# Self-attention: turning x by fp32 transposes of a copy instead of two split products with the identity

## What was changed

GpSimd no longer splits x into a high part (a rounding copy to the fp32r type) and a low part (a subtraction). It makes one plain fp32 copy of the batch, and one semaphore count takes the place of two. TensorE no longer adds two products with the identity for each block of 128 x 128 (8 instructions a batch) but issues one fp32 transpose for each (4 a batch). In the start, GpSimd copies batches 0 and 1 before it fills two rows of `stack`, where it had split batch 0 alone.

```diff
-        x_s = sb("t_x_split", [P, BODY, 2, C, D], F32R)
+        x_c = sb("t_x_copy", [P, BODY, C, D])
...
-            def split(g, n):
-                j, src = n % BODY, batch_of(g, n).rearrange("p a c d -> p (a c) d")
+            def rows_copy(g, n):
                 wait_apart(pool, xt_hi, g, n - BODY)
-                pool.tensor_copy(x_s[:, j, 0], src).then_inc(x_hi.sem, 1)
-                wait_apart(pool, x_hi, g, n)
-                pool.tensor_tensor(x_s[:, j, 1], src, f(x_s[:, j, 0]), ALU.subtract).then_inc(x_lo.sem, 1)
+                pool.tensor_copy(x_c[:, n % BODY], batch_of(g, n).rearrange("p a c d -> p (a c) d")).then_inc(x_in.sem, 1)
 
             def start():
-                credit(pool, x_hi, x_lo, norm.summed)
+                credit(pool, x_in, norm.summed)
                 norm.start_pool(pool)
-                split(0, 0)
-                wait_apart(pool, x_lo, 0, 0)
+                rows_copy(0, 0)
+                rows_copy(0, 1)
+                wait_apart(pool, x_in, 0, 1)
                 pool.memset(f(stack[96:98, :, :, 1]), -1.0).then_inc(filled, 1)
                 pool.wait_ge(filled, 2)
-                split(0, 1)
-                split(0, 2)
+                rows_copy(0, 2)
...
             def turn_x(g, n, before=2):
-                wait(pe, x_lo, g, n)
+                wait(pe, x_in, g, n)
                 wait(pe, v_done, g, n - before)
                 wait(pe, qk_lo, g, 2 * (n - 1) + 1)
                 for c in range(C):
-                    for part in range(2):
-                        last = pe.matmul(ps[:, M, c * P:(c + 1) * P], x_s[:, n % BODY, part, c], ident_r[:],
-                                         start=part == 0, stop=part == 1)
+                    last = pe.transpose(ps[:, M, c * P:(c + 1) * P], x_c[:, n % BODY, c], ident[:])
                 last.then_inc(xt_ready.sem, 1)
```

More of the change, by code:

```diff
@@ L1541, in self_attention @@
         S, T, O, M, R = 0, 2, 4, 6, 7
-        x_hi, x_lo, xt_ready, xt_hi, xt_lo = (count(n, BODY) for n in ("x_hi", "x_lo", "xt_ready", "xt_hi", "xt_lo"))
+        x_in, xt_ready, xt_hi, xt_lo = (count(n, BODY) for n in ("x_in", "xt_ready", "xt_hi", "xt_lo"))
         qk_ready, qk_hi, qk_lo = (count(n, 2 * BODY) for n in ("qk_ready", "qk_hi", "qk_lo"))
@@ L1637, in slot @@
                     norm.pool_root(pool, g, n)
-                for what, n in slots_of_batch(t, ((1, 3, split),)):
+                for what, n in slots_of_batch(t, ((1, 3, rows_copy),)):
                     if inside(n, TILES):
```

## The program it belongs to

```python
def _L3_gnn_ref(h, W, adj):                      # h is x: 16 x 512 x 128
    B, N, IN_DIM, OUT_DIM, H = (2, 2048, 128, 128, 4)
    HEAD_DIM = OUT_DIM // H
    Bn, Nn, _ = h.shape
    qkv = h @ W                                  # needs x with its 128 features on the partitions
    qkv = qkv.reshape(Bn, Nn, 3, H, HEAD_DIM).transpose(2, 0, 3, 1, 4)
    q, k, v = (qkv[0], qkv[1], qkv[2])
    mask = jnp.where(adj == 0, -jnp.inf, 0.0)
    scores = jnp.einsum('bhid,bhjd->bhij', q, k) / np.sqrt(HEAD_DIM) + mask
    attn = jax.nn.softmax(scores, axis=-1)
    out = jnp.einsum('bhij,bhjd->bhid', attn, v)
    return out.transpose(0, 2, 1, 3).reshape(Bn, Nn, OUT_DIM)
...
x = _layernorm(x + _L3_gnn_ref(x, L3_gnn_W, adj), axis=-1)
```

## Baseline

| what | value |
|---|---|
| median of 3 runs | 1560.01 us |
| the profiled execution, its own time | 1561.45 us |
| span in the profile | 1559.7 us |
| TensorE busy with matmuls | 1394.7 us (89%) |
| VectorE busy | 893.7 us (57%) |
| ScalarE busy | 579.9 us (37%) |
| GpSimd busy | 284.6 us (18%) |
| mean granted TensorE clock | 0.939 of full speed |

### Its profile

One profiled execution on the slowest core, in us unless ns is written; L12 is line 12 of the kernel. 1 busy time (PEld: TensorE's weight loads), 2 busy tenths in 40 slices (PEclk: granted clock), 3 DMA queues, 4 the chain that ended last, 5 costly groups with the idle time before them and its releaser, 6 DMA issues. The chain is left out here.

```text
span 1559.7 us, 25850 instructions
## 1 busy us (share of the span) xinstructions
PE 1394.7 (89%) x8157; PEld 1236.1 (79%) x8157; DVE 893.7 (57%) x2585; ACT 579.9 (37%) x1079; POOL 284.6 (18%) x334
## 2 busy tenths in 40 slices
PE   5799999995979979979988387778999999999997
PEld 3688888894858959959968376666999999999997
DVE  6723433434466766766767754874555565555553
ACT  2211112020255355455466133213444444444442
POOL 0044243313010120120100321451111111211001
PEclk9899999998799989989989588779999999999998
DMA  6010000001000000000000300004222232222210
GB/s 173 0 32 24 7 20 13 13 0 64 23 1 1 1 0 0 0 0 0 0 1 1 103 1 0 1 0 102 57 60 58 57 69 62 57 64 61 66 35 14
DMA packets 39353, 48.45 MB, mean 31 GB/s; under 512 B 5494, under 2 KB 23420, under 8 KB 39036
## 3 DMA queue, kind: packets, MB, share of 16 engines
q1 hardware_dynamic: 39292, 47.69, 12.2%
HBM read 18.31 MB, written 4.19 MB: 14 GB/s over the span
## 5 line engine op out<-in xcount | busy, mean ns | idle before, releaser
L1823 PEld LDWEIGHTS t_banks<-t_v,t_prob 128*128 128x128 f32 x2048 | 269.8, 193 | 21.9
L1710 DVE CUSTOM_DVE_ANT_0 t_masked<-t_banks,t_mask 128x512 f32<-128x512 f32 x256 | 176.2, 690 | 136.5 <-PE t_banks L1793 136.5
L1823 PE MATMUL t_banks<-t_v,t_prob 128*128 128x33 f32 x2048 | 250.8, 267 | 0.0
L1649 ACT ACTIVATE t_prob<-t_banks 128x512 f32<-128x512 f32 x256 | 153.1, 598 | 187.1 <-PE t_banks L1812 186.9
L876 ACT ACTIVATE d_gates<-d_banks,d_gate_bias 128x256 f32<-128x256 f32 (+2 forms) x312 | 158.7, 566 | 26.1 <-PE d_banks L98 22.3
L96 PE MATMUL d_banks<-d_h_split,d_wih_split 128*128 128x256 f32 (+2 forms) x312 | 105.4, 338 | 23.3 <-DVE d_h_split L927 18.6
L1810 PE MATMUL t_banks<-t_stack 98*128 98x512 f32 x256 | 116.9, 457 | 0.3 <-ACT t_stack L1676 0.3
L134 POOL TENSOR_SCALAR ln_var_eps<-ln_mean_var 128x4 f32<-128x4 f32 x48 | 13.0, 271 | 512.6 <-DVE ln_mean_var L126 512.6
L97 PE MATMUL d_banks<-d_h_split,d_wih_split 128*128 128x256 f32 (+2 forms) x312 | 103.4, 332 | 0.0
L98 PE MATMUL d_banks<-d_h_split,d_wih_split 128*128 128x256 f32 (+2 forms) x312 | 103.4, 331 | 0.0
L1793 PE MATMUL t_banks<-t_stack 96*128 96x512 f32 x256 | 101.4, 398 | 0.0
(11 more groups left out here) (351 smaller groups left out, 3386.7 us busy)
## 6 DMA issues: line engine op xcount, KB each, us to landing
t_stack<-t_qk SPq DMA_DIRECT2D x192, 128.0 KB, 2.4
x_all<-in_x SPq DMA_DIRECT2D x16, 256.0 KB, 5.4
xt<-in_xT SPq DMA_DIRECT2D x16, 256.0 KB, 2.7
out<-x_all SPq DMA_DIRECT2D x16, 256.0 KB, 2.3
s_adjt<-in_adjT SPq DMA_DIRECT2D x1, 1024.0 KB, 5.7
s_adj<-in_adj SPq DMA_DIRECT2D x1, 1024.0 KB, 7.9
d_at<-in_adjT SPq DMA_DIRECT2D x1, 1024.0 KB, 5.2
d_wih<-in_WihT SPq DMA_DIRECT2D x1, 1024.0 KB, 5.2
```

Source lines behind the costliest of these rows:

```text
L1649: act.activation(prob[:, m % 4, c], ps[:, T + t % 2], ACT.Exp, scale=-1.0).then_inc(exp_done.sem, 1)
L1710: dve.tensor_tensor_reduce(masked[:, t % 2], ps[:, S + t % 2], mask[:, c], 1.0, -BIG, ALU.add, ALU.min, low[:, m % 4, c:c + 1]).then_inc(m ...
L1823: last = pe.matmul(ps[:, O + m % 2, q * (DH + 1):(q + 1) * (DH + 1)], prob[:, m % 4, c, q * P:(q + 1) * P], v_w[:, j, c, h], start=c == 0, ...
```

## Measured

New time over old: 0.9948, so faster.

The changed kernel takes 1550.86 us (median of 14 runs, 1547.49 to 1553.45) against 1558.2 us for the kernel before (14 runs, 1552.61 to 1561.21). The ratio is 0.9948 with a 95% interval of 0.9938 to 0.9957, so 8.1 us less (1558.2 x 0.0052), between 6.7 and 9.7 us. The ratio on record is not the quotient of the two medians: these differ by 7.3 us, inside the same interval.

The account below looks back on a forecast made before the run. TensorE was taken to bound the self-attention: eight products' 0.89 us less four transposes' 0.40 to 0.48 us saves 0.41 to 0.49 us a batch, 6.6 to 7.8 us over 16. With 7.0 us taken: 1553.0 us, between 1549.5 and 1557.5.

Parts of the forecast that it names:

- Time taken from TensorE should come off nearly whole: In the self-attention, TensorE is busy 399.27 of 400 us, so time saved in its stream shortens the kernel almost fully.
- reserve for single waits in the shortened slot: In the shortened slot, single waits on VectorE or ScalarE may eat a little of the saving; no size given.
- GpSimd's saved pass is worth nothing: In the self-attention, GpSimd, busy 51.54 of 400 us, drops one of two passes over a batch, for no gain.
- The price of a transpose: On TensorE at full clock, one fp32 transpose costs 0.10 us if spacing scales with the clock, cautiously 0.12 us.
- The rival, that the 0.20 us would not shrink: Four transposes on TensorE cost 0.80 us, saving 1.4 us, no visible difference; chance of within 0.2%: 0.09.
- the cautious 0.12 us for a transpose: Upper bound per transpose on TensorE, a little over a 128 x 128 weight load and its product; four cost 0.48 us.
- some tenths: In the start, where three batches are turned and others wait for the result, possibly some tenths of a us more saved.
- The way to a slower kernel: Transposes on TensorE do not overlap, 421 ns each: 1.68 us a batch, 12.6 us more, 1572.6 us; chance of slower 0.04.

## Afterwards

### Why the prediction was right

Forecast were 1553.0 us, 7.0 us less than 1560.0 us, between 1549.5 and 1557.5 us. Measured were 1550.86 us, 8.1 us less than the kernel before in the same comparison (ratio 0.9948, interval 0.9938 to 0.9957). Of the 2.1 us by which the time came out under the forecast, 1.8 us are the kernel before, whose median went from 1560.0 us over 3 runs to 1558.2 us over 14. The mechanism was the forecast one.

- **The main cause.** TensorE's stream fills the self-attention, and turning a batch of x (once in 16 slots) puts four load-and-matmul pairs of 128 x 128 on it instead of eight. The turn shrank from 0.89 to 0.47 us, and the period, the time from one turn to the next, from 29.96 to 29.48 us. That is 0.49 us a batch in the slots (359.56 against 353.72 us for twelve periods, divided by 12); taken for all 16 batches it makes 7.8 us. With the transposes written as ordinary fp32 products, which the chip carries out as two pairs each, the turn took 0.89 us again and the kernel 1557.8 us against 1557.92 us: no gain.
- **"Time taken from TensorE should come off nearly whole"** held. TensorE was busy for 399.27 of 400 us before and for 400.00 of 400 us after, and no new wait appeared. The forecast's reserve for single waits in the shortened slot wasn't needed.
- **"GpSimd's saved pass is worth nothing"** held. With a second pass of 20.5 us in all put back on GpSimd, and the turn made to wait for it, the kernel took 1550.84 us with the same period of 29.47 us.
- **The price of a transpose** was the open term: 0.10 to 0.12 us, from sixteen transposes 0.20 us apart at 1.2 GHz, taken to scale with the clock. It nearly did: issued twice, each further transpose cost 0.11 us at 2.4 GHz. The rival, that the 0.20 us would not shrink and only 1.4 us be saved in all, is out: four would then have needed 0.80 us where they took 0.47. The page "Perfetto Trace Analysis" of the Trainium skill, section Transposes, asks for the transpose operation instead of a standard matmul; the trace agrees, with one pair recorded for a transpose and two for a standard fp32 product.
- **Where the sum was a little low.** The prediction took 0.41 to 0.49 us a batch, 6.6 to 7.8 us, and then 7.0 us, near the low end. The measured 0.49 us is the top of that band. The term that was a little too high is the cautious 0.12 us for a transpose: the four took 0.47 us by themselves, but they also began 0.93 us instead of 1.01 us after the first of the loads ahead of them, which counts them at 0.40 us net (0.89 - 0.49). A sum over the turn's own stretch misses that edge; one over the period holds it.
- **The start** was named as "some tenths" more. With the transposes in the start alone the kernel was 2.3 us faster (0.9 to 3.6), where three batches at 0.49 us make 1.5 us, and with them in the slots alone 6.9 us (5.0 to 8.7), where thirteen make 6.4 us. The rest is inside the intervals, and no cause beyond the turns is shown for it; the clock's draw may have a part, since more runs of the kernel with the start alone changed had a high mean clock (0.944 or more in 5 of 12, against 5 of 23).
- **The way to a slower kernel**, that each transpose holds the array for its recorded 421 ns (1572.6 us), did not happen. The recorded duration at full clock is 273 ns, and eight in a row started within 0.91 us: successive ones overlap.

The transposes did not cost the clock in the slots: it was granted at 1.00 from 1080 to 1480 us in the kernel with four a batch and in the one that issued each twice, eight a batch. The page "TensorE: Matmul & The Clock Gate" of the Trainium skill, section Part 4: PE-mode transpose, says that the full clock doesn't engage for the transpose mode; for a few transposes among products, as here, the trace does not bear that out. A long stretch of transposes alone wasn't tried: the sixteen of the earlier stage did run at 0.50, but TensorE had been idle for 7.9 us before them, so they can't tell.

### What to carry to other kernels

Where TensorE's stream sets the time, count the load-and-matmul pairs that it really carries out, from the recorded counts and not from the written lines: an fp32 transpose of 128 x 128 is one pair, a split product over high and low parts is two, and so is an ordinary fp32 product. Price them by the spacing of their starts and not by their recorded durations, and read the gain from the period of the loop, which holds the edges too and is free of what the clock does elsewhere. An engine with slack, here GpSimd, can keep or lose a pass at no visible change in the time.

### What was not expected of the hardware

- An ordinary fp32 product appears as two loads and two matmuls (64 written, 128 recorded) and costs 0.22 us at 128 x 128, the same as two fp32r products. The page "FP8 and Floating Point Precision" of the Trainium skill, section TensorE Precision Notes, speaks of 4 passes for true fp32; the profile shows two records for each, and whether each holds two passes can't be seen here.
- The first of a group of transposes gets going sooner: 0.93 us after the first load of the output products ahead of it, against 1.01 us for fp32r products and 1.02 us for ordinary fp32 ones. Its load is recorded with a median of 140 ns against 192 ns. Why wasn't tried.
- After the same 2.7 us of idle time TensorE was granted 0.58 of full speed on average over the next 12 us in the profiled execution of the kernel before and 1.00 in that of the changed one. Over the whole start, the 45 identical filler products kept it busy for 16.2 us in the one and 12.65 us in the other. Two single profiles can so differ by some 4 us in a part that the change leaves alone; 14 runs of the kernel before, with nothing changed, spread from 1552.61 to 1561.21 us.
